# Running sum of a blocked cross-attention kept transposed, its factors broadcast through DRAM, and a new order for the first scores of each part

## The diff under test

The kept sum o now has the layout of the products (head size x queries). J on TensorE and the copy to oN are gone, and so is O's transpose; GpSimd adds oT to o directly, and ScalarE writes the products of the first part straight into o. In this layout a query's factor lies along the free dimension and must be the same in all partitions. So ScalarE's queue stores alpha in DRAM (`a`, 128 x 4 values) and two steps later reads it back into all 128 partitions (`R`), and GpSimd multiplies o by it (`F`). In the last part 1 / total goes the same way (`r`, `g`, `t`), and GpSimd multiplies after the addition, for the last unit VectorE, which also reads ps_oT itself. The scores 8 and 9 (unit 1) are made among the scores 0 to 3 of unit 0 while keys are still projected. O and Z come one step later, and at the end O7 and Z7 come ahead of q0 and q1.

```diff
     return ap.bitcast(F32)
 
 
+FIRST_SCORES = (0, 8, 1, 9, 2, 3, 4, 5, 6, 7, 10, 11, 12, 13)
+
+
+def score_rank(i):
+    return FIRST_SCORES.index(i) if i < len(FIRST_SCORES) else i
+
+
+def scores_of_unit(u):
+    return max(score_rank(u * USC + k) for k in range(USC)) + 1
+
+
 def cross_order():
 
 
...
 
-    ternary_lag = {"Qb": 3, "Qc": 5, "Qd": 6, "Qe": 7, "Qf": 8, "Qg": 11}
+    ternary_lag = {"Qb": 3, "Qc": 5, "Qd": 6, "Qe": 8, "Qf": 8, "Qg": 11}
     per_part = PIECES // PARTS
     ternary_begin = [p * STEPS + 13 * j // 4 for p in range(PARTS) for j in range(per_part)]
 
...
-    late = ("C6 K5 X4 S0 V4 C7 K6 X5 S1 V5 K7 X6 S2 V6 S3 X7 V7 S4 E0 S5 E1 S6 E2 S7 E3 S8 S9 S10 S11 T0 H0 A0 "
-            "S12 T1 H1 B0 S13")
+    late = ("C6 K5 X4 S0 V4 C7 S8 K6 X5 S1 V5 S9 K7 X6 S2 V6 S3 X7 V7 S4 E0 S5 E1 S6 E2 S7 E3 S10 S11 S12 T0 H0 A0 "
+            "S13 T1 H1 B0")
 
...
             add(part, "V3")
+        if part >= 2:
+            order.append(("J", part - 1, UNITS - 1))
         add(part, late)
         for n in range(STEPS):
...
                 order.append(("H", part, n + 2))
-            if e == (1 if last else 4) and u >= 1:
+            if e == 0 and part >= 1:
+                order.append(("a", part, u))
+            if e == 2 and part >= 1:
+                order.append(("R", part, u))
+            if e == 2 and last:
+                order.append(("g", part, u))
+            if e == 2 and u >= 1 and part >= 1:
                 order.append(("J", part, u - 1))
+            if e == 1 and last:
+                order.append(("r", part, u))
+            if e == 5 and last:
+                order.append(("t", part, u))
+            if e == 7 and part >= 1:
+                order.append(("F", part, u))
             if e == 6 and u + 1 < UNITS:
                 order.append(("A", part, u + 1))
             if e == 7 and u + 1 < UNITS:
@@ -162,22 +187,20 @@
             if not last:
                 add(part + 1, early.get(n, ""))
             else:
-                if e == 4 and u >= 1:
+                if e == 5 and u >= 1:
                     order.append(("O", part, u - 1))
-                if e == 5 and u >= 1:
+                if e == 6 and u >= 1:
                     add(part, "b12" if u == UNITS - 1 else "")
                     order.append(("Z", part, u - 1))
                 add(part, {STEPS - 5: "c0", STEPS - 1: "n0"}.get(n, ""))
                 if n in output_weights:
                     order.append(("P", part, output_weights.index(n)))
-        if not last:
-            order.append(("J", part, UNITS - 1))
-    add(PARTS - 1, "b10 J7 b8 h0 b14 q0 O7 q1 Z7 m0 m1 k0 n1 h1 v0 k1 v1")
+    add(PARTS - 1, "b10 J7 b8 h0 b14 O7 Z7 q0 q1 m0 m1 k0 n1 h1 v0 k1 v1")
     return order
 
 
 def cross_attention_stage(nc, ident, ident16, neghalf, headeps, ones, p, mask_sb, o, tw, ins, q_dram, ternary_dram,
-                          dw, dw_in, diff_inputs):
+                          factor_dram, dw, dw_in, diff_inputs):
 
 
     d_kT, d_v, d_qm, fold, subs = diff_inputs
...
-        oN = m.sb("oN", [P, BANK])
+        alphaB = m.sb("alphaB", [P, BANK])
+        rB = kb
...
+        def by_head(a):
+            return a.rearrange("p (h q) -> p h q", h=GROUP)
+
+        def turned(a):
+            return a.rearrange("p (q h) -> p h q", h=GROUP)
+
...
-                    sp.wait_ge(s_ps, (n - 1) * USC)
+                    sp.wait_ge(s_ps, (n - 2) // UNITS * SCORES + scores_of_unit((n - 2) % UNITS))
-                    sp.wait_ge(oF_ps, 2 * QT)
+                    sp.wait_ge(oF_lo_done, 2 * QT)
-                    n, u, c, r = part * SCORES + i, i // USC, i // GROUP % ECH, i % GROUP
+                    n, u, c, r = part * SCORES + score_rank(i), i // USC, i // GROUP % ECH, i % GROUP
...
                     last.then_inc(pv_done, 1)
-                elif what == "J":
-                    unit = part * UNITS + i
-                    pe.wait_ge(oT_done, unit + 1)
-                    wait_free(turn_free, oN_done, unit + 1)
-                    for r in range(GROUP):
-                        last = nc.tensor.transpose(ps_turn[:, r * P:(r + 1) * P], oT[:, r * P:(r + 1) * P],
-                                                   ident[:, :])
-                    last.then_inc(oN_ps, 1)
                 elif what == "Qc":
                     pe.wait_ge(tabs_done, i + 1)
                     wait_free(turn_free if tsum_bank(i) is ps_turn else v_free, tscale_done, i + 1)
                     nc.tensor.matmul(tsum_bank(i)[:, :], blocks[:, :], tabs[:, i % 2, :], start=True, stop=True)\
                       .then_inc(tsum_ps, 1)
-                elif what == "O":
-                    pe.wait_ge(joined, part * UNITS + i + 1)
-                    wait_free(turn_free, oF_lo_done, i + 1)
-                    for r in range(GROUP):
-                        last = nc.tensor.transpose(ps_turn[:, r * P:(r + 1) * P], o[:, i, r * HD:(r + 1) * HD],
-                                                   ident[:, :])
-                    last.then_inc(oF_ps, 1)
                 elif what == "Z":
                     g, t = i // QT, i % QT
                     pe.wait_ge(oF_lo_done, i + 1)
...
-                    pe.wait_ge(oT_done, PARTS * UNITS)
+                    pe.wait_ge(o_summed, UNITS)
-                    pe.wait_ge(oF_lo_done, UNITS)
+                    pe.wait_ge(kT_lo_done, PARTS * ET)
...
                                          accum_out=part_sum[:, u % 2, r:r + 1]).then_inc(exp_done, 1)
                 elif what == "B":
-                    unit = part * UNITS + i
-                    act.wait_ge(diff_done, unit + 1)
-                    if unit >= 2:
-                        act.wait_ge(o_scaled, unit - 1)
-                    nc.scalar.activation(alpha[:, unit % 2, :], diff[:, unit % 2, :], ACT.Exp).then_inc(alpha_done, 1)
+                    if part == 0:
+                        act.wait_ge(scored, scores_of_unit(i))
+                    else:
+                        k = (part - 1) * UNITS + i
+                        act.wait_ge(diff_done, k + 1)
+                        if k >= 2:
+                            act.wait_ge(alpha_stored[k % 2], k // 2 * 16)
+                            act.wait_ge(total_scaled, k - 1)
+                        nc.scalar.activation(alpha[:, k % 2, :], diff[:, k % 2, :], ACT.Exp).then_inc(alpha_done, 1)
                     nc.scalar.copy(max_old[:, i, :], max_new[:, i, :]).then_inc(max_kept, 1)
                 elif what == "H":
                     n = part * STEPS + i
...
                     nc.scalar.copy(pT_hi[:, n % 2, :], ps_pT[n % 2][:, :]).then_inc(pT_hi_done, 1)
-                elif what == "U":
-                    unit = part * UNITS + i
-                    act.wait_ge(pv_done, (unit + 1) * ET)
-                    if unit >= 1:
-                        act.wait_ge(oN_ps, unit)
+                elif what == "U" and part == 0:
+                    act.wait_ge(pv_done, (i + 1) * ET)
+                    act.wait_ge(qT_ps, UNITS)
+                    nc.scalar.copy(o[:, i, :], ps_oT[:, :]).then_inc(oT_done, 1)
+                elif what == "U" and (part < PARTS - 1 or i < UNITS - 1):
+                    k = (part - 1) * UNITS + i
+                    act.wait_ge(pv_done, (part * UNITS + i + 1) * ET)
+                    if k >= 1:
+                        act.wait_ge(joined, k)
                     nc.scalar.copy(oT[:, :], ps_oT[:, :]).then_inc(oT_done, 1)
-                elif what == "J" and part < PARTS - 1:
-                    unit = part * UNITS + i
-                    act.wait_ge(oN_ps, unit + 1)
-                    if unit >= 1:
-                        act.wait_ge(joined, unit)
-                    nc.scalar.copy(oN[:, :], ps_turn[:, :]).then_inc(oN_done, 1)
                 elif what == "Qb":
                     act.wait_ge(tw_in, (i + 1) * 16)
                     if i >= 2:
...
                     nc.scalar.activation(tsign[:, i % 2, :], tw[:, :], ACT.Sign).then_inc(tsign_done, 1)
+                elif what == "a":
+                    k = (part - 1) * UNITS + i
+                    act.wait_ge(alpha_done, k + 1)
+                    nc.scalar.dma_start(factor_dram[k % 2], alpha[:, k % 2, :]).then_inc(alpha_stored[k % 2], 16)
+                elif what == "R":
+                    k = (part - 1) * UNITS + i
+                    act.wait_ge(alpha_stored[k % 2], (k // 2 + 1) * 16)
+                    if k >= 1:
+                        act.wait_ge(o_scaled, k)
+                    nc.scalar.dma_start(alphaB[:, :], factor_dram[k % 2].rearrange("q h -> (q h)").partition_broadcast(P))\
+                      .then_inc(alphaB_in, 16)
+                elif what == "g":
+                    act.wait_ge(rtotal_done, i + 1)
+                    nc.scalar.dma_start(factor_dram[2 + i % 2], rtotal[:, i, :]).then_inc(rtotal_stored[i % 2], 16)
+                elif what == "t":
+                    act.wait_ge(rtotal_stored[i % 2], (i // 2 + 1) * 16)
```

(121 more changed lines are left out.)

## The computation

```python
# x (2, 256, 512), ctx (2, 4096, 512); 16 query heads, 4 key/value heads, head size 128
def layer(x, ctx, mask):
    q = rmsnorm(heads(layernorm(x) @ Wq + bq), qn_w)      # 16 heads of 128
    k = rmsnorm(heads(ctx @ Wk + bk), kn_w)               # 4 heads, each shared by 4 query heads
    v = heads(ctx @ Wv + bv)
    x = x + merge(softmax(q @ k.T / sqrt(128) + mask) @ v) @ Wo
    x = x + differential_attention(layernorm(x))
    return x + ternary_ffn(layernorm(x))                  # weights quantised in groups of 64
```

## The kernel as it stood

| what | value |
|---|---|
| time, median of 3 runs | 911.19 us (910.76 to 914.97) |
| profiled execution, its own time | 911.58 us |
| its span, slowest core (all cores) | 909.5 us (904.3 to 909.5) |
| granted TensorE clock, mean of the dies | 0.990 and 0.993 |
| PE busy | 850.6 us (94%) |
| DVE busy | 608.2 us (67%) |
| ACT busy | 493.9 us (54%) |
| POOL busy | 416.5 us (46%) |
| PE busy from 252 to 430 us, one part | 172.39 of 178 us |
| PE busy from 608 to 786 us, the last part but its end | 163.21 of 178 us |

### One profiled run, no edit

The page is one execution under the profiler, slowest core; times in us unless marked ns, Lnnn a source line. Parts: engine busy times, 40 slices in busy tenths (PEclk is TensorE's granted clock), DMA queues, the critical chain, the costliest instruction groups (busy, mean ns, idle before and its releaser), DMA issues. The chain is left out here.

```text
span 909.5 us, 14777 instructions; the slowest of 8 cores (904.3 to 909.5 us)
## 1 busy us (share of the span) xinstructions
PE 850.6 (94%) x4926; PEld 672.6 (74%) x4926; DVE 608.2 (67%) x1456; ACT 493.9 (54%) x1016; POOL 416.5 (46%) x478
## 2 busy tenths in 40 slices
PE   7979999999999999999999999999998898999897
PEld 6756677777776777777767777777676676768785
DVE  4765678786655787876557878764688787753433
ACT  3454378776333687763337877633376666631411
POOL 2356118884441188844311888443116666210012
PEclk9999999999999999999999999999999999999989
DMA  8625113333010133330111333300113432220720
GB/s 251 189 81 185 34 49 99 93 99 117 13 35 31 52 99 93 100 116 13 36 35 49 99 92 102 114 12 25 47 47 106 125 111 78 79 97 1 226 100 7
DMA packets 42203, 75.83 MB, mean 83 GB/s; under 512 B 4560, under 2 KB 16848, under 8 KB 41104
## 3 DMA queue, kind: packets, MB, share of 16 engines
q1 hardware_dynamic: 42128, 74.89, 26.6%
HBM read 64.26 MB, written 10.62 MB: 82 GB/s over the span
## 5 line engine op out<-in xcount | busy, mean ns | idle before, releaser
L787 ACT CAST x_pT_hi<-x_ps_pT 128x512 fp32r<-128x512 f32 x256 | 149.9, 586 | 138.0 <-PE x_ps_oT L622 125.2
L597 PE MATMUL x_ps_s<-x_kT_hi,x_q 128*128 128x512 f32 x512 | 213.4, 422 | 10.8 <-DVE x_max_new L949 7.9
L964 DVE TENSOR_TENSOR x_pT_lo<-x_ps_pT,x_pT_hi 128x512 fp32r<-128x512 f32 x256 | 175.9, 688 | 70.7 <-ACT x_pT_hi L787 68.9
L610 PE MATMUL x_ps_pT<-all_ident,all_p 128*128 128x128 f32 x1024 | 153.9, 273 | 3.6 <-DVE x_pT_lo L964 3.6
L610 PEld LDWEIGHTS x_ps_pT<-all_ident,all_p 128*128 128x128 f32 x1024 | 126.5, 141 | 38.9 <-DVE x_pT_lo L964 7.9
L772 ACT ACTIVATE all_p<-all_p,x_max_new 128x1024 f32<-128x1024 f32 x128 | 147.6, 1153 | 5.9 <-DVE x_max_new L949 5.7
L597 PEld LDWEIGHTS x_ps_s<-x_kT_hi,x_q 128*128 128x128 f32 x512 | 96.6, 189 | 40.5 <-DVE x_max_new L949 8.9
L622 PE MATMUL x_ps_oT<-x_pT_hi,x_v_hi 128*128 128x512 f32 x256 | 121.6, 475 | 2.4 <-ACT x_oT L793 2.4
L949 DVE CUSTOM_DVE_ANT_0 all_p<-x_ps_s,all_mask,x_max_mid 128x512 f32<-128x512 f32 x128 | 94.6, 744 | 11.5 <-PE x_ps_s L597 11.5
L949 DVE CUSTOM_DVE_ANT_0 all_p<-x_ps_s,all_mask,x_max_old 128x512 f32<-128x512 f32 x128 | 94.6, 743 | 10.3 <-DMA all_mask<-in_mask 5.8
L622 PE MATMUL x_ps_oT<-x_pT_lo,x_v_hi 128*128 128x512 f32 x256 | 101.1, 395 | 0.0
(11 more groups left out here) (224 smaller groups left out, 1687.2 us busy)
## 6 DMA issues: line engine op xcount, KB each, us to landing
x_q<-q_dram SPq DMA_DIRECT2D x30, 512.0 KB, 3.6
all_tw<-in_ffn_w SPq DMA_DIRECT2D x48, 256.0 KB, 2.8
x_c_in<-in_context SPq DMA_DIRECT2D x32, 256.0 KB, 3.0
ternary_dram<-x_tr SPq DMA_DIRECT2D x48, 128.0 KB, 2.8
all_p<-in_Wq SPq DMA_DIRECT2D x4, 1024.0 KB, 13.0
q_dram<-x_q SPq DMA_DIRECT2D x8, 512.0 KB, 3.0
all_mask<-in_mask SPq DMA_DIRECT2D x8, 512.0 KB, 6.5
x_c_in<-in_Wo SPq DMA_DIRECT2D x8, 512.0 KB, 3.9
```

The lines of the kernel that those rows point to most:

```text
L597: last = nc.tensor.matmul(ps_s[n % 2][:, :], q[:, unit % 2, a, r * P:(r + 1) * P], b[:, u // QT, c * BANK:(c + 1) * BANK], start=(k == 0), ...
L610: last = nc.tensor.transpose(ps_pT[n % 2][:, r * P:(r + 1) * P], p[:, u % 2, r, e * P:(e + 1) * P], ident[:, :])
L787: nc.scalar.copy(pT_hi[:, n % 2, :], ps_pT[n % 2][:, :]).then_inc(pT_hi_done, 1)
L964: nc.vector.tensor_tensor(pT_lo[:, n % 2, :], ps_pT[n % 2][:, :], f32(pT_hi[:, n % 2, :]), ALU.subtract).then_inc(pT_lo_done, 1)
```

## A guess before measuring

TensorE was taken to bound the kernel where the change acts. From 911.2 us the forecast took 14.4, 7 and 2 us and added 3 us, giving 890.8 us; it predicted 890 us, between 881 and 901 in 8 cases of 10.

## Measured

New time over old: 1.0569, so slower.

The changed kernel takes 964.13 us against 911.42 us for the kernel before on the same chip: ratio 1.0569, with a 95% interval of 1.0548 to 1.059. It is slower by 52.7 us.

The account below looks back on a forecast made before the run.

Parts of the forecast that it names:

- the forecast's three gains: Over the kernel: 14.4 us of transposes removed, 7 us of bank waits in the last part, 2 us from earlier scores.
- The wait in ScalarE's queue is mostly covered: On ScalarE's queue: a transfer lands in about 2.8 us, two steps of 2.0 us each lie between `a` and `R`.
- 3 us for new waits: Added work on ScalarE's queue, the transfers and GpSimd: new waits cost 3 us in all.
- 14.4 us for 40 sets of transposes: On TensorE: 32 sets for J and 8 for O go, at 0.36 us each, saving 14.4 us.
- 7 us for the waits for the shared bank in the last part: Last part: TensorE waits 10.2 us for ps_turn; with J and O gone, 7 us of it counted as gain.
- 2 us for the earlier scores: Scores 8 and 9 made earlier: 2 us gained over four parts, as the waits they can fill are short.
- The forecast's rival: ScalarE's queue: late stores hold ScalarE, TensorE waits about 1.5 us in 24 units (36 us), about 924 us; slower: 0.05.

## Review

### Why the prediction was wrong

The forecast was 890 us and faster, with 0.90 on that side; 964.1 us came. The main causes of the outcome, each isolated by a run, are two. The transfers of the factors cost 32 us: without them the kernel took 908.4 us and with them 940.3, Qe being 7 steps behind its piece in both. And Qe, the VectorE step of the ternary weights (the compare that says which weights are kept) that the change moved from 7 to 8 steps behind its piece, costs 24 us: with that number alone put back the changed kernel fell from 964.1 to 940.3 us. Without both it took 908.4 us, ratio 0.9961 (0.9946 to 0.9976) to the kernel before. So the rest of the change gains 3.6 us net (2.2 to 4.9), where the forecast's three gains came to 23.4 us. Together 32 + 24 - 4 = 52 us, the loss that was measured.

- **The number of one line.** The diff has `"Qe": 8` for `"Qe": 7`, and the forecast gave it neither a term nor a rival. ScalarE writes |w| of a piece into one of two buffers, and must wait until GpSimd has used what is in it. One step later for VectorE's compare made GpSimd's use of it late, and ScalarE, which takes its work in order, stood 29.6 us in all at that instruction (0.6 us with the number back). Behind it stand the copies that TensorE needs. This step was left out of the sum.
- **"The wait in ScalarE's queue is mostly covered", 3 us for new waits.** This term was a tenth of the 32 us that the transfers cost. The landing was taken from a store of 2.8 us in the kernel before, which had no broadcasts. In the changed kernel the store of alpha landed in 4.0 us, the broadcast in 7.1, and the store of 1 / total in 8.8, because it was issued behind a broadcast on the same queue; with that order swapped it landed in 4.5 us and the kernel took 951.9 us, 12 us less. With the broadcasts cut to 8 of 128 partitions, Qe at 7, it took 919.3 us (918.3 to 925.5). So 18 to 21 of the 32 us are the size of the broadcasts, part of it by way of the store that stands behind them, and 11 to 14 the stores, their waits and the small transfers. The forecast had no term for the load of the broadcasts: it slows the loads of others, such as the output weights, from 3.9 to 6.8 us. The Trainium skill says on the page "DMA: Bandwidth & Descriptors", section "Issuing engines are not separate DMA queues", that transfers of all issuing engines run on the same 16 DMA engines and interleave; the 3.9 and 6.8 us agree.
- **Where that cost falls.** From the first to the last copy of products in the second and third part the transfers cost 0.1 and 2.6 us (127.9 and 129.8 against 127.7 and 127.2, Qe at 7), so there the 3 us nearly held. In the last part, where there are two pairs of them a unit and the output weights are loaded too, they cost 25.7 us (154.2 against 128.5 for seven units). There ScalarE and with it TensorE had gaps of up to 7.1 us, and the granted clock fell from 1.00 to 0.96 and then 0.85. These gaps and clocks are those of the changed kernel; with Qe at 7 the longest gap was 8.6 us and the granted clock 0.94 (604 to 782 us) and then 0.88 (to 866 us). How much of the 25.7 us is the clock was not isolated.
- **14.4 us for 40 sets of transposes.** The transposes are gone and the first part of the context, in which GpSimd has no work on the kept sum, became 6.9 us shorter (120.9 against 127.8 us, Qe at 7), more than the 2.9 us of its eight sets. In the second and third part nothing was gained: 127.7 and 127.2 us against 126.8 in the kernel before. The forecast held that GpSimd's multiplication stays, and gave it nothing beyond those 3 us. It grew from 1.04 to 1.56 us, and VectorE's compare, when it meets GpSimd's work on the sum, takes up to 1.78 us instead of 0.42. The 12 compares of a part took 5.0 us in the first part and 11.5 in the second and in the third, and these two parts are 6.3 to 6.9 us longer than the first. So TensorE was the bound only while VectorE kept up, as the traces have it; no run took GpSimd's work on the sum away by itself.
- **7 us for the waits for the shared bank in the last part.** Those waits (10.2 us) vanished as said, but even without any transfer TensorE waited 11.6 us there for the operand of the output projection, and seven units took 128.5 us against 124.8. The end is longer too: from the last unit's products to the matmuls of the next stage that follow its query projection (L694 before, L709 after) it was 10.3 us before and 16.7 without transfers and with Qe at 7. The output projection of that unit no longer has the query projection ahead of it; TensorE waited 1.8 us for its operand and then ran it at 0.43 us a matmul, against 0.23 before. That is the lower level of the clock, granted at 0.66 from 810 to 820 us, where the kernel before had 1.00. No run put this order back.
- **2 us for the earlier scores.** Too low, the one error to the good side: each of the three borders between parts is 2.0 us shorter in the kernel without transfers, and the first unit ends 2.8 us earlier with Qe at 7, 8.7 us in all. The run does not part the scores from the other moves around the borders.
- **The other side.** The forecast's rival, a late store that holds ScalarE's queue and through it TensorE, had the right kind of mechanism, put at 924 us. Its price was for equal waits in 24 units and not for the last part, where they came, and 0.05 was too small a chance for it.

### What to carry to other kernels

A small change of order in the diff deserves a term of its own: look up which buffer the moved step frees, who waits for that in its own order, and how many steps lie between. A factor that is broadcast through DRAM is not a small transfer, since 2 KB become 256 KB; price its load on the other transfers, and put the store that someone will wait for ahead of the bulk on its queue. When TensorE's share of work is taken away, ask which engine comes next and whether the work that stays beside it shares ports with that engine; here this and a longer end left 3.6 us of an expected 23.

### What the runs showed of the hardware that was not expected

- The same 8.46 MB in the same 9216 packets on ScalarE's queue took 7.4% of the DMA engines' time when the broadcasts read the just written DRAM buffer, and 4.2% when they read an input of the kernel (6.6 and 8.0% in two more kernels that read the buffer). The cause was not isolated.
- A store of 128 x 16 bytes landed in 8.8 us (median) behind a broadcast of 256 KB on the same queue and in 4.5 us ahead of it.
- A VectorE instruction of 0.42 us with two inputs in SBUF took 1.77 us, until 0.28 us after the end of the GpSimd instruction that had started 0.08 us before it.
